# Four-stage graph kernel: statistics in two halves, x loaded at the end of stages, count turns spread over windows

## The chip, the cores and the metric

The kernel runs on one core of a Trainium2 chip. The metric is the device time of one execution in microseconds (us), the median of several runs. Profiled executions are separate from the timed runs. Five engines work side by side and wait for one another through semaphores: TensorE (PE, matrix products and transposes, with its weight loads as PEld), VectorE (DVE), ScalarE (ACT), GpSimd (POOL) and SyncE (SP, which issues DMA transfers; ACT and POOL can issue them too). PE runs at one of two clock levels, 1.2 and 2.4 GHz; the profile gives the granted clock as a share of the higher one.

## The reference, cut to what matters

x has 1024 rows of 512 numbers. Each of four layers adds to x what it computes from the layer norm of x:

```
def _layernorm(x, axis=-1, eps=1e-05):
    m = jnp.mean(x, axis=axis, keepdims=True)
    v = jnp.var(x, axis=axis, keepdims=True)
    return (x - m) / jnp.sqrt(v + eps)
...
    x = x + _L0_gnn_ref(_layernorm(x, axis=-1), edge_index, L0_gnn_weight, L0_gnn_bias)
    x = x + _L0_ffn_ref(_layernorm(x, axis=-1)[None], L0_ffn_gate_w, ...)[0]
    x = x + _L1_gnn_ref(_layernorm(x, axis=-1), L1_gnn_gate_W, ..., edge_index)
    x = x + _L1_ffn_ref(_layernorm(x, axis=-1)[None], L1_ffn_controller, L1_ffn_f1, L1_ffn_f2)[0]
```

The first layer is a graph convolution: a symmetric 0/1 adjacency matrix from 17408 edges, scaled by the roots of the degrees, times x @ weight. The second is a mixture of 16 experts of which each row takes two. The third is again on the graph: four experts with two layers each, sums over neighbours counted with multiplicity, two experts for each row. The fourth groups the rows by 16, chooses one row of a group for each of 64 sets, and runs a small network for each set.

## The kernel before, in words

The 1024 rows are eight tiles of 128 (`TT = 8`), the 512 columns four chunks (`DC = 4`). There are four stages, one function each: `stage_graph`, `stage_moe` (the mixture), `stage_sage` (the layers, with `sage_inputs` and `sage_layers`) and `stage_sets`. A stage is one or two blocks; within a block every engine has its own instruction list, written out by hand, and semaphores alone order the engines. At a block's end all engines wait for one another, so the slowest of them opens the next block.

Layer norm: `row_stats` (DVE) takes the statistics of a tile, `norm_stats` aggregates them for all tiles into mean and variance (`mv`), copies the variance into `var` and takes its inverse root in 13 small steps (`rsqrt_steps`), and `norm_tile` writes one normalised tile. `turn_tile` (PE) transposes a tile and `take_tile` (ACT) copies it out of PSUM into `xnT`.

The graph stage counts edges by products of one-hot codes. DVE writes `hot_code` (L407) into five slots, ACT writes `hot_lo` in blocks (`low_hots`), and PE multiplies them, ten products for each of 16 windows of 64 columns (L524); DVE adds each window into `exact` (`take_window`). Behind each window PE does one product of h = xn @ weight (`weigh`, L480). From window 12 on it also transposes finished tiles of counts (`turn_count`, L492: two halves of four transposes), for which ACT must first have copied the tile before out of PSUM (`take_sign`, which writes the signs, L585, and the count rows, L588). The rest of h follows the windows. When all signs are there DVE builds the adjacency (`adj`, L417) and the root of the degrees (`dinv`, L64 to L74), ACT scales h (L604), and PE multiplies (L551).

From the mixture on, x lives in DRAM (`x_dram`): POOL scatters each tile's result into it with an adding DMA. At the start of `sage_inputs` SP loads the eight tiles of x back (`load_x`, L85); then DVE takes statistics, root and norm of all eight tiles and after that the low parts of all eight (L1338), while PE turns the tiles and sums rows over neighbours (`sum_rows`, L1210: 16 products a tile, sources 0 to 3 and 4 to 7). At the end of `sage_layers` SP loads x again and DVE takes its statistics there; `stage_sets` starts with aggregation, root and norm, PE turns all eight tiles, and two products give the logits (L2124, one for each half of the rows), from which DVE chooses (`add_tie`, `choose`) and makes block masks (`block`).

## Time and profile before

| | |
|---|---|
| median of 3 timed runs | 1178.85 us |
| lowest and highest of them | 1178.68 and 1186.28 us |
| the profiled execution, its own time | 1192.72 us |
| span of the profiled execution | 1190.9 us |
| mean granted clock | 0.918 |
| busy: PE, PEld, DVE, ACT, POOL | 84%, 65%, 52%, 43%, 17% of the span |

The busy shares are averages over four stages that differ. What a change in one stage is worth is read from that stage's own order of time: which engine's wait ends last there, and what releases it.

### The profile page before, as it was taken

The page shows a single profiled execution, that of the slowest core. Times are in us where ns is not written, and L with a number is a line of the kernel's source. Part 1 is how long each engine was busy: PE and PEld are TensorE (multiplying, and loading weights), DVE is VectorE, ACT ScalarE, POOL GpSimd, SP SyncE. Part 2 cuts the span into 40 slices and gives each one's busy share as a digit, 9 for nine tenths or more (in the row PEclk, how much of TensorE's full clock was granted, in tenths as well). Part 3 has the DMA queues.
Part 4 walks back from the last instruction along what each step waited for, and adds up shares of the span by engine and source line. Part 5 has one row for each costly group of instructions (what it writes and reads, how often), then busy time and mean ns, then how long its engine had stood idle before and what let it go on. Part 6 is the DMA issues. An engine that isn't in the chain of part 4 may idle for free. (4 is left out here: it accounts for less than half of the span.)

```text
span 1190.9 us, 18365 instructions
## 1 busy us (share of the span) xinstructions
PE 1002.6 (84%) x5424; PEld 778.7 (65%) x5425; DVE 619.9 (52%) x1471; ACT 512.2 (43%) x993; POOL 198.8 (17%) x257
## 2 busy tenths in 40 slices
PE   2787974889999898997097979979997999774898
PEld 1334551878898787886075758858885888662664
DVE  7784845665667575675454633333233324226535
ACT  6964601664656564564131233233233323222643
POOL 3000000222233222222000022112301320230100
PEclk9897986899999998999598989999998999896999
DMA  3002029696779999592211244434433542245221
GB/s 119 1 2 106 36 94 328 221 304 201 229 243 288 325 252 329 165 273 40 81 71 53 80 137 129 111 110 125 102 102 115 134 97 80 53 106 217 72 89 53
DMA packets 73797, 168.92 MB, mean 142 GB/s; under 512 B 7872, under 2 KB 8272, under 8 KB 73232
## 3 DMA queue, kind: packets, MB, share of 16 engines
q1 hardware_dynamic: 61040, 134.19, 33.6%
q0 software_dynamic: 12704, 34.06, 12.9%
q8 instruction: 29, 0.48, 0.2%
q14 instruction: 24, 0.20, 0.0%
HBM read 137.99 MB, written 30.24 MB: 141 GB/s over the span
## 5 line engine op out<-in xcount | busy, mean ns | idle before, releaser
L1058 PEld LDWEIGHTS ps_h<-rowsT,w_sb 128*128 128x128 f32 x1536 | 178.0, 195 | 3.5 <-issue 1.4
L1058 PE MATMUL ps_h<-rowsT,w_sb 128*128 128x128 f32 x1536 | 178.3, 278 | 1.0 <-ACT rowsT L1078 1.0
L117 PE MATMUL ps_y<-w_hl,hT_hl 128*128 128x512 f32 x576 | 148.7, 414 | 15.2 <-DVE hT_hl L1165 14.7
L117 PEld LDWEIGHTS ps_y<-w_hl,hT_hl 128*128 128x128 f32 x576 | 109.9, 196 | 47.0 <-DVE hT_hl L1165 22.5
L117 PE MATMUL ps_f<-w_hl,meanT 128*128 128x512 f32 x384 | 97.6, 406 | 2.5 <-DVEq L1766 2.5
L117 PE MATMUL ps_f<-w_hl,xnT 128*128 128x512 f32 x384 | 92.5, 390 | 0.0
L117 PEld LDWEIGHTS ps_f<-w_hl,meanT 128*128 128x128 f32 x384 | 75.1, 197 | 18.7 <-issue 2.9
L1128 DVE TENSOR_TENSOR w_hl<-w_sb,w_hl 128x1024 fp32r<-128x1024 f32 x64 | 75.4, 1220 | 14.6 <-ACT w_hl L1084 14.6
L117 PEld LDWEIGHTS ps_f<-w_hl,xnT 128*128 128x128 f32 x384 | 72.6, 189 | 15.2
L1675 ACT ACTIVATE h<-h 128x512 f32<-128x512 f32 x32 | 20.2, 632 | 133.8 <-DVE h L1778 133.8
L1102 ACT ACTIVATE hT<-ps_h,b1T 128x128 f32<-128x128 f32 x192 | 54.4, 365 | 52.7 <-PE ps_h L1058 52.4
L1084 ACT ACTIVATE w_hl<-w_sb 128x1024 fp32r<-128x1024 f32 x64 | 63.8, 1046 | 21.1 <-DMA w_sb<-in_L_ffn_w 21.0
L1842 PE MATMUL ps_g<-countT,aT 128*128 128x512 f32 x272 | 69.4, 400 | 0.0
L117 PE MATMUL ps_z<-w_hl,hT 128*128 128x512 f32 x204 | 63.3, 452 | 5.6 <-DVE hT L1801 5.6
L407 DVE TENSOR_SCALAR hot_code<-iota,ends 128x512 f16<-128x512 f16 x160 | 46.3, 349 | 25.0 <-PE ps_c L524 23.3
L1842 PEld LDWEIGHTS ps_g<-countT,aT 128*128 128x128 f32 x272 | 50.2, 189 | 11.1
L524 PE MATMUL ps_c<-hot_code,hot_lo 128*128 128x512 f16 x160 | 46.1, 433 | 8.9 <-DVE hot_code L407 5.8
L1613 POOL DMA_INDIRECT h_rows<-h_dram,index_h x21 | 27.1, 1289 | 154.8 <-POOLq L1657 141.9
L117 PEld LDWEIGHTS ps_z<-w_hl,hT 128*128 128x128 f32 x204 | 42.4, 218 | 16.0 <-DVE hT L1801 7.2
L117 PE MATMUL ps_z<-w_hl,mT 128*128 128x512 f32 x204 | 51.8, 402 | 0.0
L994 POOL COPY index<-rowlist 128x1 uint32 x24 | 11.9, 496 | 215.7 <-ACT shares L1076 215.7
L1257 DVE TENSOR_TENSOR w_hl<-x,w_hl 128x2048 fp32r<-128x2048 f32 x16 | 36.6, 2290 | 18.3 <-ACT w_hl L1251 11.1
(388 smaller groups left out, 1617.3 us busy)
## 6 DMA issues: line engine op xcount, KB each, us to landing
w_sb<-in_L_ffn_w SPq DMA_DIRECT2D x16, 2048.0 KB, 8.7
w_sb<-in_L_ffn_w SPq DMA_DIRECT2D x32, 1024.0 KB, 11.2
h_dram<-h SPq DMA_DIRECT2D x32, 257.0 KB, 3.1
x<-in_L_gnn_Wl SPq DMA_DIRECT2D x8, 1024.0 KB, 6.0
x<-in_L_gnn_Wr SPq DMA_DIRECT2D x8, 1024.0 KB, 5.5
f_sb<-in_L_ffn_f SPq DMA_DIRECT2D x2, 4096.0 KB, 14.6
count_dram<-count_rows SPq DMA_DIRECT2D x8, 512.0 KB, 2.6
affine<-in_L_ffn_b SPq DMA_DIRECT2D x16, 256.0 KB, 8.2
```

What stands on the lines that cost most here:

```text
L117: ins = pe.matmul(ps, left(a, i), right(b, i), start=start and u == 0, stop=stop and u == len(terms) - 1, **kw)
L407: dve.tensor_scalar(hot_code[:, i % G, :], iota_16[:, :], ends[:, 1, bass.ds(first + i, 1)], float(-WN * w), ALU.subtract, ALU.is_equal).t ...
L524: pe.matmul(ps_c[:, w % 2, :], low_hot(first, i), hot_code[:, i % G, :], start=i == 0, stop=True, skip_group_check=True).then_inc(slots_fr ...
L994: pool.tensor_copy(index[:, :], rowlist[:, bass.ds(following, 1)]).then_inc(index_ready, 1)
L1058: ins = pe.matmul(ps_h[:, f, :], w1_sb[:, b, c, f * P:(f + 1) * P], rowsT[:, c, :], start=c == 0, stop=c == DC - 1)
L1084: act.activation(w2_hl[:, b, 0, quarter(i), :], w2_sb[:, quarter(i), :], ACT.Copy).then_inc(w2_high, 1)
L1102: ins = act.activation(hT[:, f, :], ps_h[:, f, :], ACT.Gelu, bias=b1T[:, bass.ds(e * FC + f, 1)])
L1128: dve.tensor_tensor(w2_hl[:, b, 1, quarter(i), :], w2_sb[:, quarter(i), :], w2_hl[:, b, 0, quarter(i), :].bitcast(F32), ALU.subtract).then ...
L1257: dve.tensor_tensor(hl[:, 1, part, :], st.x[:, 0:DC, :], hl[:, 0, part, :].bitcast(F32), ALU.subtract).then_inc(ly.w_ready, 1)
L1613: pool.indirect_dma_start(out=out, out_offset=None, in_=dram, in_offset=bass.IndirectOffsetOnAxis(ap=index[:, :], axis=0)).then_inc(arrive ...
L1675: act.activation(h32[:, u % 2, 0:D], h32[:, u % 2, 0:D], ACT.Relu).then_inc(f_ready, 1)
L1842: ins = pe.matmul(ps_g[:, :], aT[:, 0, s, :], rows_of(part, s), start=s == 0 and part == 0, stop=s == TT - 1 and part == 1, skip_group_che ...
```

## The change

- `norm_stats` and `x_stats` take a range of tiles; the root reads the variance from `mv`, and the copy into `var` is gone.
- `load_x` takes a part: SP loads the even tiles and ACT the odd ones. Both do so at the end of the block before, behind the wait for the last scatter, in the mixture as well as in the layers.
- `sage_inputs` and `stage_sets` take statistics, root and norm of four tiles and then of the other four; in `sage_inputs` the low parts of four tiles stand behind each half, and PE does the first halves of the neighbour sums of tiles 0 and 1 in a row. In `stage_sets` PE and ACT follow by halves, the statistics come out of the layers' block, and some low parts stand later in DVE's list.
- `stage_graph`: the four products of h tile 0 go ahead of the windows; one count tile is turned behind each of the windows 11 to 15, and the last three stand between threes of h products. ACT's list follows.

PE's list at the end of the windows in the graph stage (L480 and L479 are products of h, L492 and L491 transposes of counts, L524 and L526 the last count product), before:

```order
L524 MATMUL ps_c<-hot_code,hot_lo 128x512
L480 MATMUL ps_m<-wgt,xnT 128x512
L492 MATMUL ps_t<-ident,exact 128x128 x8
L480 MATMUL ps_m<-wgt,xnT 128x512 x4
L492 MATMUL ps_t<-ident,exact 128x128 x8
L480 MATMUL ps_m<-wgt,xnT 128x512 x12
L551 MATMUL ps_m<-h_hl,adj 128x512 x48
```

and with the change:

```order
L526 MATMUL ps_c<-hot_code,hot_lo 128x512
L479 MATMUL ps_m<-wgt,xnT 128x512
L491 MATMUL ps_t<-ident,exact 128x128 x8
L479 MATMUL ps_m<-wgt,xnT 128x512 x3
L491 MATMUL ps_t<-ident,exact 128x128 x8
L479 MATMUL ps_m<-wgt,xnT 128x512 x3
L491 MATMUL ps_t<-ident,exact 128x128 x8
L479 MATMUL ps_m<-wgt,xnT 128x512 x3
L491 MATMUL ps_t<-ident,exact 128x128 x8
L479 MATMUL ps_m<-wgt,xnT 128x512 x3
L553 MATMUL ps_m<-h_hl,adj 128x512 x48
```

Turns 6 and 7 were behind the last window with four and twelve h products after them; now turns 4 to 7 are there, with three h products behind each. The windows 12 to 14 had two turns each; 11 to 15 have one.

PE's list at the start of `sage_inputs` (transposes of tiles 0 and 1, then neighbour sums; the rows with `rest` are in a branch that is taken only where counts are too large), before:

```order
L1416 MATMUL ps_t<-ident,xn 128x128 x8
L1210 MATMUL ps_a<-xn_hl,countT 128x512 x14
L1202 COMPARE_AND_BRANCH
L1206 MATMUL ps_a<-xn_hl,rest 128x512 x16
L1202 UNCONDITIONAL_BRANCH
L1210 MATMUL ps_a<-xn_hl,countT 128x512 x2
L1416 MATMUL ps_t<-ident,xn 128x128 x4
L1210 MATMUL ps_a<-xn_hl,countT 128x512 x8
```

and with the change:

```order
L1424 MATMUL ps_t<-ident,xn 128x128 x8
L1218 MATMUL ps_a<-xn_hl,countT 128x512 x22
L1210 COMPARE_AND_BRANCH
L1214 MATMUL ps_a<-xn_hl,rest 128x512 x16
L1210 UNCONDITIONAL_BRANCH
L1218 MATMUL ps_a<-xn_hl,countT 128x512 x2
L1424 MATMUL ps_t<-ident,xn 128x128 x8
L1218 MATMUL ps_a<-xn_hl,countT 128x512 x6
```

The first eight products of tile 1 moved ahead of the second half of tile 0.

DVE's list there, from the last step of the root on (L108 normalises, L1338 and L1346 make low parts), before:

```order
L74 SCALAR_TENSOR_TENSOR rstd<-tmp,rstd 128x8
L108 TENSOR_SCALAR xn<-x,mv,rstd 128x512 x8
L1338 TENSOR_TENSOR xn_hl<-xn,xn_hl 128x512 x8
L1341 TENSOR_TENSOR gw_hl<-gw,gw_hl 128x4x4
L1344 TENSOR_SCALAR inv<-deg_in 128x8
```

and with the change, from the last step of the first half's root:

```order
L74 SCALAR_TENSOR_TENSOR rstd<-tmp,rstd 128x4
L108 TENSOR_SCALAR xn<-x,mv,rstd 128x512 x4
L1346 TENSOR_TENSOR xn_hl<-xn,xn_hl 128x512 x4
L79 BN_STATS stats<-x 128x6 x4
L101 BN_AGGR mv<-stats 128x2 x4
L64 TENSOR_SCALAR half<-mv 128x4
```

The statistics and the root of the second four tiles stand behind the low parts of the first four.

The diff, cut to its core:

```diff
@@ -81,11 +81,11 @@
 
-def load_x(sp, st):
+def load_x(eng, st, part):
 
-    for t in range(TT):
-        sp.dma_start(st.x[:, t, :], st.x_dram[t * P:(t + 1) * P, :]).then_inc(st.x_in[t // 2], 16)
+    for t in range(part, TT, 2):
+        eng.dma_start(st.x[:, t, :], st.x_dram[t * P:(t + 1) * P, :]).then_inc(st.x_in[t // 2], 16)
 
 
-def x_stats(dve, step, st, number):
+def x_stats(dve, step, st, number, first=0, end=TT):
 
-    for t in range(TT):
+    for t in range(first, end):
         if t % 2 == 0:
@@ -96,9 +96,9 @@
 
-def norm_stats(dve, step, st):
+def norm_stats(dve, step, st, first=0, end=TT):
 
-    for t in range(TT):
+    these = slice(first, end)
+    for t in range(first, end):
         ins = dve.bn_aggr(st.mv[:, t, :], st.stats[:, t, :])
     step(ins)
-    step(dve.tensor_copy(st.var[:, :], st.mv[:, :, 1]))
-    rsqrt_steps(dve, step, st.rstd[:, :], st.var[:, :], LN_EPS, st.half[:, :], st.tmp[:, :])
+    rsqrt_steps(dve, step, st.rstd[:, these], st.mv[:, these, 1], LN_EPS, st.half[:, these], st.tmp[:, these])
 
@@ -145,3 +145,2 @@
         self.mv = sb("mv", [P, TT, 2])
-        self.var = sb("var", [P, TT])
         self.rstd = sb("rstd", [P, TT])
@@ -497,2 +496,5 @@
                 pe.wait_ge(w_in, 32)
+                pe.wait_ge(lohi_ready, 1)
+                for c in range(DC):
+                    weigh(0, c)
                 pe.wait_ge(consts, 2)
@@ -525,17 +527,17 @@
                                   skip_group_check=True).then_inc(slots_free, 1)
-                    weigh(w // DC, w % DC)
                     if w >= 12:
-                        for t in ((0, 1), (2, 3), (4, 5), (6,))[w - 12]:
-                            pe.wait_ge(window_taken, 2 * t + 2)
-                            turn_count(t)
+                        pe.wait_ge(h_ready, 1)
+                    weigh(1 + w // DC, w % DC)
+                    if w >= 11:
+                        pe.wait_ge(window_taken, 2 * (w - 11) + 2)
+                        turn_count(w - 11)
 
-                for c in range(DC):
-                    pe.wait_ge(h_ready, 1)
-                    weigh(4, c)
-                pe.wait_ge(window_taken, NW)
-                turn_count(TT - 1)
-                for m in range(5, TT):
+                for i in range(3 * DC):
+                    m = 5 + i // DC
                     pe.wait_ge(h_ready, m - 3)
-                    for c in range(DC):
-                        weigh(m, c)
+                    weigh(m, i % DC)
+                    if i % 3 == 2 and i < 9:
+                        t = 5 + i // 3
+                        pe.wait_ge(window_taken, 2 * t + 2)
+                        turn_count(t)
 
@@ -574,5 +576,2 @@
                     take_tile(act, ps_t, st, t, xnT_ready, xnT_turned)
-                for k in range(4, EC // LB):
-                    low_hots(k)
-
                 def take_h(m):
@@ -591,11 +590,13 @@
 
-                for m in range(3):
-                    take_h(m)
-                for t in range(TT - 1):
+                for k in range(4, EC // LB):
+                    if k == 10:
+                        take_h(0)
+                    low_hots(k)
+                take_h(1)
+                take_h(2)
+                for t in range(TT):
                     take_sign(t)
-                for m in range(3, 5):
-                    take_h(m)
-                take_sign(TT - 1)
-                for m in range(5, TT):
-                    take_h(m)
+                    if t in (0, 4, 5, 6):
+                        take_h(max(3, t))
+                take_h(TT - 1)
                 act.wait_ge(dinv_ready, 1)
@@ -982,2 +983,6 @@
 
+                    _, n, last = expert(sp, EX // 2 - 1, 1)
+                    sp.wait_ge(y_moved, (last + n + 2) * 16)
+                    load_x(sp, st, 0)
+
                 @block.gpsimd
@@ -1120,2 +1125,5 @@
                                                ).then_inc(copied, 1)
+                    _, n, last = expert(act, EX // 2 - 1, 1)
+                    act.wait_ge(y_moved, (last + n + 2) * 16)
+                    load_x(act, st, 1)
 
@@ -1315,3 +1323,2 @@
             def _(sp):
-                load_x(sp, st)
                 sp.dma_start(gw[:, :, :], gate_w.rearrange("(c p) e -> p c e", p=P)).then_inc(loaded, 16)
@@ -1331,10 +1338,11 @@
                 step = kit.dve_chain.on(dve)
-                x_stats(dve, step, st, 1)
-                norm_stats(dve, step, st)
-                for t in range(TT):
-                    norm_tile(dve, st, xn, t).then_inc(xn_ready, 1)
-                for t in range(TT):
-                    dve.wait_ge(high_ready, t + 1)
-                    dve.tensor_tensor(xn_hl[:, 1, t, :], xn[:, t, :], xn_hl[:, 0, t, :].bitcast(F32), ALU.subtract
-                                      ).then_inc(low_ready, 1)
+                for first in (0, TT // 2):
+                    x_stats(dve, step, st, 1, first, first + TT // 2)
+                    norm_stats(dve, step, st, first, first + TT // 2)
+                    for t in range(first, first + TT // 2):
+                        norm_tile(dve, st, xn, t).then_inc(xn_ready, 1)
+                    for t in range(first, first + TT // 2):
+                        dve.wait_ge(high_ready, t + 1)
+                        dve.tensor_tensor(xn_hl[:, 1, t, :], xn[:, t, :], xn_hl[:, 0, t, :].bitcast(F32),
+                                          ALU.subtract).then_inc(low_ready, 1)
                 dve.wait_ge(gate_copied, GW_HIGH)
@@ -1444,2 +1452,5 @@
                 turn(xn[:, 1, :], XN(1))
+                for t in range(2):
+                    sum_rows(pe, ps_a[:, t, :], st, xn_hl, t, many, rest, rest_in, rest_used, t + 1,
+                             low_ready if t == 0 else None, range(0, TT // 2))
                 for t in range(TT):
@@ -1449,4 +1460,5 @@
                         turn(xn[:, 2 * t, :], XN(2 * t))
-                    sum_rows(pe, ps_a[:, t % 2, :], st, xn_hl, t, many, rest, rest_in, rest_used, t + 1,
-                             low_ready if t == 0 else None, range(0, TT // 2))
+                    if t >= 2:
+                        sum_rows(pe, ps_a[:, t % 2, :], st, xn_hl, t, many, rest, rest_in, rest_used, t + 1,
+                                 None, range(0, TT // 2))
                     if 1 <= t < 4:
@@ -1599,3 +1611,3 @@
                 sp.wait_ge(z_moved, (first + tiles + 1) * 16)
-                load_x(sp, st)
+                load_x(sp, st, 0)
 
@@ -1708,3 +1720,5 @@
                         split_high(act, st, ly, w1, 4 * e + 4)
-                    over_tiles(act, e, tile)
+                    tiles, first = over_tiles(act, e, tile)
+                act.wait_ge(z_moved, (first + tiles + 1) * 16)
+                load_x(act, st, 1)
 
@@ -1824,3 +1838,2 @@
                     over_tiles(dve, e, tile)
-                x_stats(dve, step, st, 2)
 
@@ -2026,5 +2039,7 @@
                 step = kit.dve_chain.on(dve)
-                norm_stats(dve, step, st)
-                for t in range(TT):
-                    norm_tile(dve, st, st.xn, t).then_inc(xn_ready, 1)
+                for first in (0, TT // 2):
+                    x_stats(dve, step, st, 2, first, first + TT // 2)
+                    norm_stats(dve, step, st, first, first + TT // 2)
+                    for t in range(first, first + TT // 2):
+                        norm_tile(dve, st, st.xn, t).then_inc(xn_ready, 1)
                 dve.wait_ge(consts, 1)
@@ -2075,8 +2090,6 @@
 
-                for t in range(4):
-                    low(t)
                 add_tie(0)
                 choose(0)
-                low(4)
-                low(5)
+                for t in range(4):
+                    low(t)
                 add_tie(1)
@@ -2085,2 +2098,4 @@
                 block(1)
+                low(4)
+                low(5)
                 short_mask(0)
@@ -2118,5 +2133,5 @@
                 pe.wait_ge(loaded, 16)
-                for t in range(TT):
-                    turn_tile(pe, ps_t, st, t, xn_ready, xnT_ready, xnT_turned)
                 for q in range(2):
+                    for t in range(q * TT // 2, (q + 1) * TT // 2):
+                        turn_tile(pe, ps_t, st, t, xn_ready, xnT_ready, xnT_turned)
                     pe.wait_ge(xnT_ready, (q + 1) * TT // 2)
@@ -2205,6 +2220,7 @@
             def _(act):
-                for t in range(TT):
-                    take_tile(act, ps_t, st, t, xnT_ready, xnT_turned)
-                for t in range(TT):
-                    act.activation(xn_hl[:, 0, t, :], st.xn[:, t, :], ACT.Copy).then_inc(high_ready, 1)
+                for first in (0, TT // 2):
+                    for t in range(first, first + TT // 2):
+                        take_tile(act, ps_t, st, t, xnT_ready, xnT_turned)
+                    for t in range(first, first + TT // 2):
+                        act.activation(xn_hl[:, 0, t, :], st.xn[:, t, :], ACT.Copy).then_inc(high_ready, 1)
                 for t in range(TT):
```

## Rows read from the trace of the kernel before

**Rows 1.** Busy time by engine and granted clock (PEclk), two stretches of the graph stage

```profile
36.00:41.60 5.60, 5.33 (x12) 2.14 (x13) 4.40 (x15) 5.54 (x16) 0.00 (x0) 0.55 0.00 0
...
99.90:111.10 11.20, 8.54 (x28) 4.25 (x28) 3.82 (x11) 4.26 (x13) 0.00 (x0) 0.65 0.23 94
```

**Rows 2.** PE in order of time, graph stage: start, length, line, operation, count, wait

```profile
79.51 2.62 PE L524 MATMUL ps_c<-hot_code,hot_lo 128*128 128x512 f16 x10 [0.40 <-DVE hot_code L407]
...
83.38 2.55 PE L524 MATMUL ps_c<-hot_code,hot_lo 128*128 128x512 f16 x10 [0.39 <-DVE hot_code L407]
...
86.63 1.04 PE L492 MATMUL ps_t<-ident,exact 128*128 128x128 f32 x8
89.65 1.06 PE L492 MATMUL ps_t<-ident,exact 128*128 128x128 f32 x8 [1.98 <-ACT count_rows L588]
...
111.14 4.45 PE L524 MATMUL ps_c<-hot_code,hot_lo 128*128 128x512 f16 x10 [0.72 <-issue]
...
121.80 10.47 PE L480 MATMUL ps_m<-wgt,xnT 128*128 128x512 f32 x24
134.73 12.59 PE L551 MATMUL ps_m<-h_hl,adj 128*128 128x512 f32 x48 [2.46 <-DVE h_hl L427]
```

**Rows 3.** ACT in order of time, graph stage

```profile
87.27 1.09 ACT L585 ACTIVATE sign<-ps_t 128x512 f16<-128x512 f32 x2 [3.64 <-PE ps_t L492]
...
132.30 0.60 ACT L580 ACTIVATE h<-ps_m 128x512 f32<-128x512 f32 x1 [2.83 <-PE ps_m L480]
133.00 5.01 ACT L604 ACTIVATE h_hl<-h,dinv 128x512 fp32r<-128x512 f32 x8
```

**Rows 4.** DVE in order of time, graph stage

```profile
126.65 1.22 DVE L417 SCALAR_TENSOR_TENSOR adj<-exact,sign 128x1024 fp32r<-128x1024 f32 x1
...
130.53 0.17 DVE L74 SCALAR_TENSOR_TENSOR dinv<-tmp,dinv 128x8 f32<-128x8 f32 x1
```

**Rows 5.** The variance copy on DVE: count, shortest/median/longest ns, first and last start

```profile
L102 DVE COPY var<-mv x4: 170/260/1543, 19.3 to 1083.8; 128x8 f32<-128x8 f32 x4
```

**Rows 6.** POOL and PE near the start of the graph stage

```profile
13.88 6.92 POOL L300 MEMSET exact<- 128x8192 f32 x1 [9.03 <-DVE lohi L352]
...
32.93 1.56 PE L512 MATMUL ps_c<-hot_code,hot_lo 128*128 128x512 f16 x5 [2.42 <-DVE hot_code L388]
```

**Rows 7.** SP and POOL where the mixture stage ends

```profile
577.17 3.65 SPq L85 DMA_DIRECT2D x<-x_dram  x8
...
577.20 0.13 POOL L1326 IOTA iota_i<- 128x4 int32 x1 [4.51 <-POOLq L963]
```

**Rows 8.** DVE in order of time, start of the layers' inputs

```profile
580.52 1.28 DVE L79 BATCH_NORM_STATS2 stats<-x 128x6 f32<-128x512 f32 x2 [13.79 <-DMA x<-x_dram]
...
590.47 3.74 DVE L108 TENSOR_SCALAR xn<-x,mv,rstd 128x512 f32<-128x512 f32 x8
594.12 4.90 DVE L1338 TENSOR_TENSOR xn_hl<-xn,xn_hl 128x512 fp32r<-128x512 f32 x8
```

**Rows 9.** Waits there: us in total, times, longest

```profile
DVE stats L79 <- DMA x<-x_dram: 15.1, 3, 13.8
```

**Rows 10.** PE in order of time, start of the layers' inputs

```profile
594.86 6.70 PE L1210 MATMUL ps_a<-xn_hl,countT 128*128 128x512 f32 x16 [1.37 <-DVE xn_hl L1338]
...
604.05 2.10 PE L1210 MATMUL ps_a<-xn_hl,countT 128*128 128x512 f32 x8
```

**Rows 11.** Busy time and granted clock (PEclk) where the sets stage starts

```profile
1083.00:1094.50 11.50, 6.32 (x33) 4.99 (x33) 8.38 (x36) 3.96 (x7) 2.64 (x9) 0.59 0.91 335
```

**Rows 12.** POOL and DVE where the layers end and the sets start

```profile
1072.96 0.18 POOL L1665 COPY index_a<-gathered 128x1 uint32 x1 [3.80 <-DMA x_dram<-x,index_z]
...
1087.24 3.74 DVE L108 TENSOR_SCALAR xn<-x,mv,rstd 128x512 f32<-128x512 f32 x8
```

**Rows 13.** PE in order of time, start of the sets stage

```profile
1094.48 7.08 PE L2124 MATMUL ps_w<-xnT,ctl 128*64 128x512 f32 x16
...
1103.40 2.11 PE L2149 MATMUL ps_w<-block_mask,xn_hl 128*128 128x512 f32 x8 [1.44 <-DVE block_mask L2071]
```

4 lines of the change are left out of this document (2 added, 2 removed).

## The prediction, made before the change was run

> **What bounds the kernel now.** The page comes first, for the busy shares (the table above): TensorE (PE) is far ahead of the other engines, so time is lost only where PE waits or runs at the lower of its clock levels. I then read the granted clock stretch by stretch, and in each stretch with a wait or a low clock PE's own order of time, to see which engine it waits for.
>
> In the graph stage two things are to be seen. A window of ten count products comes every 3.87 us while nothing else stands between windows (79.51 to 83.38) [rows 2]. From window 12 on PE turns two finished count tiles behind each window. The first turn takes 1.04 us, but the second begins 3.02 us after it (86.63 to 89.65), with PE idle for 1.98 us until ACT has copied the first one out [rows 2]. The stall repeats behind the next two windows, the clock falls (0.65 of full over 99.9 to 111.1, that is, mostly the 1.2 GHz level instead of 2.4) [rows 1], and window 15 begins only at 111.14 and takes 4.45 us [rows 2]. After it the last copy of h ends at 132.9 and only then ACT can scale h at 133.00 [rows 3]; PE begins the adjacency product at 134.73 [rows 2].
>
> At the end of the mixture stage every engine waits for POOL, whose queue goes idle for 4.51 us before the next stage's first instruction. SP issues the x loads only after that, at 577.17 [rows 7]. DVE waits for x three times, 15.1 us, 13.8 of them for the first pair [rows 9], takes the first statistics at 580.52, normalises at 590.47 and makes the low parts from 594.12 to 599.02 [rows 8]. PE's first neighbour sum runs beside these low parts, 16 products in 6.70 us, ending at 601.56 [rows 10].
>
> **The count turns, graph stage.** From window 11 on each window now carries one turn, and what is left of the h products (12 of them) stands in threes between the last three turns. ACT needs 3.02 us from one turn to the next. A window with a turn takes 3.87 + 1.04 = 4.9 us, and three h products with a turn 3 x 0.87 + 1.04 = 3.65 us (24 rows in 10.47 us are 12 products of 0.87) [rows 2]. Both are longer than 3.02, so PE no longer waits for ACT. Window 11 starting at 79.51 as before, window 15 starts at 79.51 + 4 x 4.9 = 99.1 and ends at 101.7 with its 2.6 us. Then come the last h product beside it (0.87), turn 4 (1.04) and three groups of 3.65: turn 7 ends at 114.6 and starts at 113.5. ACT had the sign tile 1.73 us after a turn's start (87.27 + 1.09 - 86.63) [rows 2, 3], so at 115.2; DVE's last adjacency tile and the 13 steps of the root took 4.05 us together (126.65 to 130.53 + 0.17) [rows 4], so 119.3. The last three h products end at 117.2 and ACT's copy of h (0.60) at about 118 [rows 3]: not late. So h is scaled at 119.3 instead of 133.00: **13.7 us gained**. Bounds: 10 if the loads of PE's registers add a microsecond per window with a turn, 16 if a turn hides in the wait of 0.40 that each window now has [rows 2].
>
> What was before the windows also moves. The four products of h tile 0 go ahead of them: 4 x 0.87 = 3.5 us, of which 2.42 lie in a wait of PE for DVE's first codes [rows 6], so the windows start between 0 and 1.1 later; I take 0.6, the middle. Against this stands the clock: the first window and its step take 5.6 us at 0.55 [rows 1] instead of 3.87, 1.7 us more, and a PE that is busy through the old wait should keep 2.4 GHz. Net 1.1 gained, from -1.1 to +2.2. The copy of h tile 0 that ACT takes between its one-hot blocks (0.60) [rows 3] costs nothing as long as these blocks run ahead of the windows; otherwise 0.6.
>
> **The copy of the variance** goes in all four stages. It took 170 to 260 ns, and 1543 the first time, at 19.3 [rows 5]. That one ends at 20.84, when POOL's memset of the counts ends too (13.88 + 6.92 = 20.80) [rows 6]: it waited. The first step of the root now reads the same strided column at the same moment. It either waits in the copy's place (gain 0.2) or does not (1.5). The nearest row is the copy itself, so 0.2, and 0.2 more for the mixture stage. The Trainium skill, page "SBUF — State Buffer", section "Who interferes with whom", says that copies and tensor-scalar forms alike can take the port pair that VectorE shares with GpSimd and then wait out the other's instruction. By that rule the step waits as the copy did (0.2 here); by its contrary the sum would be 1.3 larger.
>
> **x for the layers.** SP and ACT now issue four loads each as soon as the last scatter has landed, under POOL's 4.51 us: at about 572.7 instead of 577.17 [rows 7]. First data came 3.35 us after the issue (577.17 to 580.52) [rows 7, 8], so x is there when the stage opens at 577.2. The issues themselves take 3.65 / 8 = 0.46 us each [rows 7]; the 1.8 us of either queue lie under POOL's wait, and nothing is queued behind ACT's. DVE's path: before, 9.95 us from the first statistics to the first normalised tile (580.52 to 590.47), less 15.1 - 13.8 = 1.3 of waits [rows 8, 9], is 8.65 for eight tiles and one root. Half of the tiles saves 4 x 0.64 of statistics and, as an estimate, 0.3 of aggregation: 5.8. With four tiles normalised (4 x 0.47) and four low parts (4 x 0.61) [rows 8] a half takes 10.1 us, so both end at 577.2 + 20.2 = 597.4 against 599.02: a second root costs 2.5, the loads give back 4.7. PE does the first halves of sums 0 and 1 meanwhile. Sum 0 can end two products (0.42 each) after the last low part, at 598.2. Sum 1 needs two low steps of xnT after a few small steps (some 2 us, an estimate from the 0.61 steps), a turn and its second half, 2.10 us: 602.1 against 604.05 + 2.10 = 606.15 [rows 10]. PE has no wait after that, so **4.0 us gained**. Bounds: 2.5, if POOL's wait grows or the second halves run at 0.42 per product, and 5.
>
> **x for the sets.** DVE's statistics leave the end of the layers, so the barrier goes by POOL: 1072.96 + 0.18 + 4.51 = 1077.7 [rows 7, 12] instead of 1083.0 [rows 11]. A half here takes 5.8 + 1.9 = 7.7 us: first half at 1085.4, second at 1093.1. Before, all tiles were normalised at 1087.24 + 3.74 = 1090.98 [rows 12]: four come 3.7 us earlier, four 2.1 later. What PE needs after the last tile was 3.5 us of turns (1090.98 to 1094.48) and 7.08 of logits, now half of these: 1093.1 + 3.5 + 3.5 = 1100.1 against 1101.56 [rows 13], a gain of 1.5 at best. But DVE's block mask, for which PE waited 1.44 us before 1103.40 [rows 13], now has two low parts (1.2 us) behind it and ahead of the second choice, on which the next turn of the mask hangs. So I take **0**. Bounds: +1.5, and -3.5 if the first logits fall wholly into the low clock (0.59 over this stretch [rows 11]), since half of 7.08 then takes twice as long.
>
> **Sum.** 13.7 + 1.1 + 0.4 + 4.0 + 0 = 19.2 us. The profiled execution took 1192.72 us (span 1190.9 and 1.8 around it), so it should become 1173.5. The median of the runs shown is 1178.85, 13.9 less. All terms are waits and orders of instructions, so I carry them over whole: 1159.7.
>
> **Rivals.** (a) *The clock takes part back.* With h early, PE idles from about 117.2 to 121.0 before the adjacency product, 3.8 us instead of 2.46 [rows 2], and again before the sets. If it comes back at 1.2 GHz, the first 16 products take 0.42 instead of 12.59 / 48 = 0.26 us each [rows 2, 10], 2.5 us, and the sets lose 3.5: gain 13.2, 1165.7. For it speaks that a PE half idle did fall [rows 1]; against it that the wait of 2.46 did not bring it down. The Trainium skill, page "TensorE: Matmul & The Clock Gate", section "HAM oscillation — how this bites in real kernels", says that idle gaps between groups of products bring the throttle back for the work after them; that is this rival, with the same 1165.7. (b) *The loads are hidden anyway or the barrier stretches*: issuing on ACT and SP lets the barrier come later by what it saved, and the layers gain nothing: 15.2, 1163.7. Against it, POOL alone ends the wait [rows 7]. (c) *The turns are spread but the end is not earlier*: ACT's copies or the register loads cost some 1.5 us per step, and half the graph term goes: 1166.5. (d) *Slower*: the spread turns keep PE too little busy and the whole stretch from window 11 runs at 1.2 GHz. A window then takes 4.45 [rows 2], plus doubled 1.74 and 2.08 and 0.40 = 8.7: window 15 would end at 118.8, turn 7 start at 142.4, h be scaled at 148.2, 15.2 us later than now. With 4.4 gained elsewhere that is +10.8: 1189.6. It decides once some two thirds of the stretch are at the low level, since between 13.7 gained and 15.2 lost the other 5.5 us are used up there. Against it, the plain windows ran with PE waiting only 0.40 of 3.87 us [rows 2].
>
> **How the numbers follow.** Forecast 0.62; (a) 0.15, (b) 0.10, (c) 0.10, (d) 0.03. The range takes in (a) to (c) and the outer bounds together with some microseconds by which the phase of the clock shifts in the stages that don't change: 1152 to 1168. A change of 1% (11.8 us) is about what this kernel's runs can tell from none: faster by more 0.87, within it 0.11, slower 0.02.
>
> **What the profile after would show.** Right: one turn behind each of windows 11 to 15 with no wait on ACT's copies, ACT scaling h near 119 us, x loads issued before POOL's wait ends and the first statistics without a wait, sum 0 of the layers in two pieces. Wrong: PE waiting for ACT between turns, a granted clock near 0.5 between 80 and 120, a barrier later than POOL's wait, or first logits of the sets at twice their length.

## The result and the profile after

The changed kernel takes 1164.57 us (median of 4 runs, 1160.58 to 1165.66) against 1180.67 us for the kernel before on the same chip: ratio 0.985, interval 0.9807 to 0.9893. By the medians it is 16.1 us faster; the interval reaches from 12.6 to 22.8. The profiled execution took 1164.51 us, its span 1162.8.

Busy time and granted clock (PEclk) of the changed kernel in four stretches of the graph stage, which answer to [rows 1] (length; busy us and number of rows of PE, PEld, DVE, ACT, POOL; clock; DMA share; GB/s):

```profile
36.00:41.60 5.60, 4.64 (x16) 1.64 (x16) 4.58 (x17) 5.54 (x15) 0.00 (x0) 1.00 0.01 3
79.11:99.00 19.89, 18.69 (x89) 9.61 (x89) 14.73 (x51) 9.45 (x25) 0.00 (x0) 1.00 0.20 81
99.00:111.00 12.00, 12.00 (x51) 6.85 (x51) 11.44 (x24) 8.21 (x21) 0.00 (x0) 1.00 0.33 135
119.00:123.00 4.00, 4.00 (x10) 2.89 (x11) 4.00 (x7) 4.00 (x7) 0.00 (x0) 0.57 0.00 0
```

Where the clock was at 0.55 and 0.65 before, it is at 2.4 GHz (1.00) here, and from 99 to 111 us PE is busy without a gap. Only behind PE's wait for the adjacency does it fall (0.57 over 119 to 123). The whole stretch from window 11 to the adjacency product, before and with the change:

```profile
79.51:134.73 55.22, 43.80 (x157) 21.47 (x157) 31.65 (x91) 23.11 (x57) 0.00 (x0) 0.88 0.19 77
```

```profile
79.11:118.28 39.17, 33.95 (x148) 17.96 (x149) 30.67 (x91) 22.22 (x56) 0.00 (x0) 1.00 0.26 108
```

It is 16.05 us shorter. PE idles 6.2 us less (5.22 instead of 11.42; the three stalls of 1.98 us made 5.9) and is busy 9.85 us less: 3.5 of these are the four products of h that now stand ahead of the windows, the rest is clock. PE, DVE and ACT in order of time, the rows that answer to [rows 2 to 4]:

```profile
87.84 2.48 PE L526 MATMUL ps_c<-hot_code,hot_lo 128*128 128x512 f16 x10 [0.38 <-issue]
...
91.01 1.04 PE L491 MATMUL ps_t<-ident,exact 128*128 128x128 f32 x8
92.37 2.48 PE L526 MATMUL ps_c<-hot_code,hot_lo 128*128 128x512 f16 x10 [0.33 <-issue]
...
101.17 2.74 PE L479 MATMUL ps_m<-wgt,xnT 128*128 128x512 f32 x6
103.75 1.04 PE L491 MATMUL ps_t<-ident,exact 128*128 128x128 f32 x8
...
110.65 1.04 PE L491 MATMUL ps_t<-ident,exact 128*128 128x128 f32 x8
...
111.28 1.08 ACT L584 ACTIVATE sign<-ps_t 128x512 f16<-128x512 f32 x2 [0.70 <-PE ps_t L491]
...
116.29 0.17 DVE L74 SCALAR_TENSOR_TENSOR dinv<-tmp,dinv 128x8 f32<-128x8 f32 x1
...
116.55 5.01 ACT L605 ACTIVATE h_hl<-h,dinv 128x512 fp32r<-128x512 f32 x8 [1.65 <-DVEq L422]
...
118.28 13.10 PE L553 MATMUL ps_m<-h_hl,adj 128*128 128x512 f32 x48 [4.02 <-DVE h_hl L426]
```

No turn waits for ACT any more; ahead of these windows stand 0.33 and 0.38 us of PE's own issue. A window with a turn takes 4.53 us (87.84 to 92.37; the four of them 4.15 to 4.71), a three of h products with its turn 3.45 (103.75 to 107.20). ACT scales h at 116.55 instead of 133.00, and the adjacency product begins at 118.28 instead of 134.73.

The root's first step on DVE by line (count, shortest/median/longest ns, first and last start), in the place of the copy of [rows 5]:

```profile
L64 DVE TENSOR_SCALAR half<-mv x6: 169/170/1546, 19.3 to 1060.5; 128x4 f32<-128x4 f32 x4, 128x8 f32<-128x8 f32 x2
```

The copy is gone, and the step behind it waits in its place: 1546 ns at 19.3 us, beside POOL's memset (13.88 to 20.80 us, as before), where the copy had taken 1543.

All engines in order of time where the mixture ends and the layers' inputs start, which answers to [rows 7 to 10]:

```profile
553.46 1.76 SPq L85 DMA_DIRECT2D x<-x_dram  x4
553.46 1.81 ACTq L85 DMA_DIRECT2D x<-x_dram  x4
...
558.27 0.13 POOL L1333 IOTA iota_i<- 128x4 int32 x1 [4.51 <-POOLq L964]
558.30 2.47 DVE L79 BATCH_NORM_STATS2 stats<-x 128x6 f32<-128x512 f32 x4 [10.50 <-PEq L964]
...
563.68 1.92 DVE L108 TENSOR_SCALAR xn<-x,mv,rstd 128x512 f32<-128x512 f32 x4
...
566.35 5.65 PE L1218 MATMUL ps_a<-xn_hl,countT 128*128 128x512 f32 x16
...
575.12 2.49 DVE L1346 TENSOR_TENSOR xn_hl<-xn,xn_hl 128x512 fp32r<-128x512 f32 x4
...
575.86 3.28 PE L1218 MATMUL ps_a<-xn_hl,countT 128*128 128x512 f32 x8 [3.86 <-DVE xn_hl L1346]
...
580.45 2.10 PE L1218 MATMUL ps_a<-xn_hl,countT 128*128 128x512 f32 x8
```

POOL's wait of 4.51 us is unchanged and still opens the stage; the loads are issued 4.8 us ahead of it, and DVE waits for the stage, not for x. Neighbour sum 1 ends 24.3 us behind POOL's first instruction (558.27 to 582.55); before it was 28.95 (577.20 to 606.15).

The start of the sets stage, which answers to [rows 12, 13], and the clock there, which answers to [rows 11]:

```profile
1050.36 0.14 POOL L2018 IOTA tie_i<- 64x16 int32 x1 [5.08 <-POOLq L1586]
...
1060.94 5.63 PE L2139 MATMUL ps_w<-xnT,ctl 128*64 128x512 f32 x8 [0.69 <-ACT xnT L174]
...
1062.96 1.92 DVE L108 TENSOR_SCALAR xn<-x,mv,rstd 128x512 f32<-128x512 f32 x4
...
1069.75 3.65 PE L2139 MATMUL ps_w<-xnT,ctl 128*64 128x512 f32 x8 [0.69 <-ACT xnT L174]
...
1075.23 2.14 PE L2164 MATMUL ps_w<-block_mask,xn_hl 128*128 128x512 f32 x8 [1.44 <-DVE block_mask L2086]
```

```profile
1050.40:1066.50 16.10, 9.37 (x24) 4.49 (x24) 14.48 (x56) 4.46 (x8) 2.54 (x9) 0.55 0.78 309
```

The barrier goes by POOL, as predicted, but POOL's queue is idle for 5.08 us ahead of it, where the prediction took the 4.51 of the mixture's end. The first half of the logits takes 5.63 us, the second 3.65: the first lies in the low clock, and PE's turns of tiles 4 to 7, whose input was complete at 1064.88, stand behind it.

### The profile page after: what moved, and what is told of

Read it like the earlier page. It is cut to its first block and busy times, and to the rows that moved or that the text cites. A ratio compares the mean times of both kernels' runs of the same rounds, so it can differ in the third digit from the quotient of the medians.

```text
span 1162.8 us, 18411 instructions
## 1 busy us (share of the span) xinstructions
PE 992.1 (85%) x5424; PEld 773.5 (67%) x5425; DVE 619.5 (53%) x1493; ACT 511.7 (44%) x993; POOL 198.9 (17%) x257
## 3 DMA queue, kind: packets, MB, share of 16 engines
q10 hardware_dynamic: 1152, 2.10, 0.5%
## 5 line engine op out<-in xcount | busy, mean ns | idle before, releaser
L117 PE MATMUL ps_y<-w_hl,hT_hl 128*128 128x512 f32 x576 | 147.0, 410 | 14.8 <-DVE hT_hl L1173 14.3
L1136 DVE TENSOR_TENSOR w_hl<-w_sb,w_hl 128x1024 fp32r<-128x1024 f32 x64 | 75.4, 1220 | 14.2 <-ACT w_hl L1089 14.2
L1687 ACT ACTIVATE h<-h 128x512 f32<-128x512 f32 x32 | 20.2, 632 | 133.6 <-DVE h L1792 133.6
L1089 ACT ACTIVATE w_hl<-w_sb 128x1024 fp32r<-128x1024 f32 x64 | 63.8, 1047 | 20.2 <-DMA w_sb<-in_L_ffn_w 20.2
L117 PEld LDWEIGHTS ps_z<-w_hl,hT 128*128 128x128 f32 x204 | 41.5, 213 | 15.7 <-DVE hT L1815 7.1
L526 PE MATMUL ps_c<-hot_code,hot_lo 128*128 128x512 f16 x160 | 40.8, 387 | 7.8 <-DVE hot_code L406 6.4
```

What stands on the lines that cost most here:

```text
L117: ins = pe.matmul(ps, left(a, i), right(b, i), start=start and u == 0, stop=stop and u == len(terms) - 1, **kw)
L526: pe.matmul(ps_c[:, w % 2, :], low_hot(first, i), hot_code[:, i % G, :], start=i == 0, stop=True, skip_group_check=True).then_inc(slots_fr ...
L1089: act.activation(w2_hl[:, b, 0, quarter(i), :], w2_sb[:, quarter(i), :], ACT.Copy).then_inc(w2_high, 1)
L1136: dve.tensor_tensor(w2_hl[:, b, 1, quarter(i), :], w2_sb[:, quarter(i), :], w2_hl[:, b, 0, quarter(i), :].bitcast(F32), ALU.subtract).then ...
```

## The experiments

All are timed against the kernel before. The table gives the ratio with its interval, and from each run's trace the length in us of five stretches, worked out from the starts of PE's rows (and of POOL's first row of the layers' inputs): start to the adjacency product; first to last of the mixture (PE's first product there to POOL's first row of the next stage); from that row to the end of the 32nd neighbour product (sum 1); from there to the end of PE's last turns in the layers; from there to the first block mask product. Two stretches are left out: from the adjacency product to the mixture (36.4 to 38.2 us) and the rest of the sets (87.5 us, 89.6 with the sets whole).

| kernel | ratio | to adjacency | mixture | inputs | layers | sets |
|---|---|---|---|---|---|---|
| before | | 134.73 | 406.05 | 28.95 | 456.24 | 41.01 |
| before, again | 1.0017 (1.0003 to 1.0032) | 133.82 | 396.34 | 29.03 | 455.68 | 41.12 |
| changed | 0.985 (0.9807 to 0.9893) | 118.28 | 402.93 | 24.27 | 452.19 | 40.49 |
| changed, again | 0.9866 (0.9836 to 0.9896) | 119.29 | 402.57 | 24.34 | 455.91 | 40.35 |
| turns alone | 0.9859 (0.9831 to 0.9888) | 118.40 | 399.64 | 28.25 | 452.00 | 41.08 |
| turns back | 0.9976 (0.9957 to 0.9995) | 134.75 | 397.44 | 25.14 | 452.79 | 40.62 |
| turns early | 0.9818 (0.9799 to 0.9837) | 117.66 | 396.65 | 24.93 | 452.46 | 40.73 |
| layers whole | 0.9854 (0.9828 to 0.9881) | 118.42 | 403.12 | 23.83 | 456.30 | 40.23 |
| layers' load late | 0.9872 (0.9847 to 0.9898) | 118.81 | 401.59 | 27.91 | 453.65 | 38.30 |
| sets whole | 0.9882 (0.9854 to 0.9909) | 118.24 | 405.17 | 25.04 | 453.99 | 40.99 |
| h 0 late | 0.9889 (0.9866 to 0.9913) | 120.60 | 400.49 | 24.44 | 456.20 | 40.36 |
| wait filled | 0.9863 (0.9839 to 0.9888) | 118.28 | 403.60 | 24.27 | 452.28 | 40.40 |
| early turns alone | 0.9893 (0.987 to 0.9916) | 117.77 | 402.55 | 28.86 | 451.96 | 41.00 |
| early and whole | 0.9821 (0.9795 to 0.9848) | 116.94 | 399.13 | 23.84 | 456.18 | 40.47 |

Two things are to be read off first. The kernel before against itself gives 1.0017 with an interval that leaves out 1: a difference under some 0.3% says nothing. And the mixture, in which no product was moved, takes anything from 396 to 406 us, the layers 452 to 456; the two traces of before alone span the whole width of the mixture. Its length goes with its mean granted clock: 401.6 to 406.0 us in the traces at 0.920 to 0.933, 396.3 to 402.6 in those at 0.936 to 0.944. Timed runs of one kernel differ in the same way: of the six of the turns alone the shortest three (1160.6 to 1161.1 us) have a mean granted clock of 0.935, the others (1166.7 to 1169.4) of 0.928 to 0.933. A median of some six runs therefore carries an uncertainty of a few us, which its interval shows.

### Is the profile of before typical, and what are the turns worth alone?

> The kernel before, unchanged, profiled a second time. Theory 1 (the turns' waits and what follows them are the cost): the adjacency product again begins near 134.7 us, with PE's 1.98 us waits behind windows 12 to 14 and a granted clock near 0.65 between 100 and 111. Theory 2 (the profile shown was an unlucky one: its clock fell in the graph stage and the median's does not): the waits are there, but no low clock between 99 and 116, the adjacency product begins near 129 and the span is nearer 1180 than 1191.

Granted clock and PE's third stalled turn in the second trace of before:

```profile
34.00:41.00 7.00, 5.22 (x13) 1.97 (x13) 4.92 (x16) 6.94 (x19) 0.00 (x0) 0.53 0.00 0
...
79.00:99.00 20.00, 14.60 (x61) 6.98 (x60) 11.07 (x35) 7.23 (x19) 0.00 (x0) 0.91 0.13 54
99.00:118.00 19.00, 14.54 (x60) 7.76 (x61) 9.37 (x25) 8.46 (x24) 0.00 (x0) 0.82 0.27 111
```

```profile
107.54 1.07 PE L492 MATMUL ps_t<-ident,exact 128*128 128x128 f32 x8 [1.98 <-ACT count_rows L588]
```

The three stalls of 1.98 us and the low clock come again, at other windows (0.91 and 0.82), and the adjacency product begins at 133.82. So theory 2 falls: the graph stage shown was typical. Its span near 1180 us did come, but from another stage: of the 11.0 us by which the first profile's span was longer (1190.9 against 1179.9), 9.7 lie in the mixture (406.05 against 396.34).

The kernel before with only the changes of `stage_graph`:

```diff
+                for c in range(DC):
+                    weigh(0, c)
...
-                    weigh(w // DC, w % DC)
+                    weigh(1 + w // DC, w % DC)
+                    if w >= 11:
...
+                        turn_count(w - 11)
...
-                for m in range(3):
-                    take_h(m)
...
+                take_h(1)
+                take_h(2)
```

> The kernel before with only the graph stage of the change (h tile 0 ahead of the windows, one turn a window, the last turns between threes). Theory 1: the adjacency product begins near 118.3 us as in the whole change, and the median falls by about 16 us. Theory 2: it also begins near 118.3, but the median falls by only 10 to 11 us, since a usual run of before has no low clock there.

The adjacency product begins at 118.40; the ratio of 0.9859 is 16.6 us, from 13.2 to 19.9. That is theory 1's number, and within its interval the whole gain of the change.

The changed kernel was then run again. Had the layers' inputs kept their gain to the end, it was expected 4 to 5 us under the turns alone, otherwise level with them. It came out level: 15.9 us under before (12.3 to 19.4), beside 16.6.

The changed kernel with these lines put back:

> The changed kernel with the graph stage of before: what is left is x loaded at the ends of stages, halves, and the variance copy gone. If the terms of the layers and the sets add up as the two traces show them (4.7 and 0.5 us), the median is 5 us under before. Rival: what the layers gain is given back later or hidden, and the median is within 1.5 us of before.

2.8 us under before, from 0.6 to 5.1: between the expectation and its rival, telling neither apart, and no larger than the 0.3% by which before differed from itself. The stretch itself does gain: 25.14 against 29.0 in the inputs.

### What the layers' inputs gain, and from which part

x loaded in the stage again, by both queues, halves kept:

```diff
-                    _, n, last = expert(sp, EX // 2 - 1, 1)
-                    sp.wait_ge(y_moved, (last + n + 2) * 16)
-                    load_x(sp, st, 0)
...
             def _(sp):
+                load_x(sp, st, 0)
```

> The changed kernel with x for the layers loaded at the start of the layers' inputs, still half by SP and half by ACT; halves kept. If the early load is what gives the gain, neighbour sum 1 ends 3.3 us later (27.6 us behind the barrier instead of 24.3), with the barrier where it is; if halves alone give it, the sum ends within 1 us of 24.3. If the early loads hold the barrier up, it comes earlier here by up to 1 us.

```profile
556.76 1.76 SPq L85 DMA_DIRECT2D x<-x_dram  x4
...
556.79 0.13 POOL L1326 IOTA iota_i<- 128x4 int32 x1 [4.51 <-POOLq L964]
...
560.19 2.62 DVE L79 BATCH_NORM_STATS2 stats<-x 128x6 f32<-128x512 f32 x4 [13.81 <-DMA x<-x_dram]
...
577.88 3.29 PE L1210 MATMUL ps_a<-xn_hl,countT 128*128 128x512 f32 x8 [3.73 <-DVE xn_hl L1339]
```

The sum ends 27.91 us behind the barrier instead of 24.3: the early loads give 3.6 us. Beside before (28.99, mean of two traces), the halves with two queues and without the copy thus give 1.1 us when the load is late. POOL's wait is 4.51 in both, so issuing from SP and ACT did not move the barrier.

Statistics to low parts for all eight tiles at once, loads early:

```diff
-                for first in (0, TT // 2):
-                    x_stats(dve, step, st, 1, first, first + TT // 2)
...
+                x_stats(dve, step, st, 1)
+                norm_stats(dve, step, st)
```

> The changed kernel with statistics, root, norm and low parts of the layers' inputs for all eight tiles at once; loads and PE's order as changed. From rows of the changed kernel the low parts end 2.4 us earlier but PE's first transposes come 4 us later. Theory of the prediction (the loads give the gain, the second root costs 2.5 us): neighbour sum 1 ends within 1 us of the changed kernel's 24.3 us behind the barrier, or before it. Rival (the halves give the gain, since PE starts early): it ends 2 us or more later, near 26.5.

```profile
559.11 0.13 POOL L1333 IOTA iota_i<- 128x4 int32 x1 [4.51 <-POOLq L964]
...
570.85 4.90 DVE L1345 TENSOR_TENSOR xn_hl<-xn,xn_hl 128x512 fp32r<-128x512 f32 x8
...
571.59 8.62 PE L1218 MATMUL ps_a<-xn_hl,countT 128*128 128x512 f32 x24 [1.37 <-DVE xn_hl L1345]
...
580.84 2.10 PE L1218 MATMUL ps_a<-xn_hl,countT 128*128 128x512 f32 x8
```

DVE's low parts end 16.6 us behind the barrier (575.75) instead of 19.3 (577.61), so the second root does cost DVE 2.7 us. But PE starts its sums 4.4 us later (12.5 behind the barrier against 8.1) and ends them 0.4 to 0.5 us earlier (23.83 against 24.27 and 24.34). Over all traces the inputs take 23.83 and 23.84 us whole and 24.27 to 25.14 by halves, with the loads early. The rival, that the halves give the gain, falls: beside the early loads they cost some tenths of a us or more.

### The sets

PE's turns and logits and DVE's statistics to norm for all eight tiles at once, with x still loaded early:

```diff
-                for q in range(2):
-                    for t in range(q * TT // 2, (q + 1) * TT // 2):
-                        turn_tile(pe, ps_t, st, t, xn_ready, xnT_ready, xnT_turned)
+                for t in range(TT):
+                    turn_tile(pe, ps_t, st, t, xn_ready, xnT_ready, xnT_turned)
+                for q in range(2):
```

> The changed kernel with statistics, root, norm, turns and logits of the sets for all eight tiles at once; x still loaded early and its statistics in this stage. From durations of the changed kernel's rows the last tile is normalised 2.6 us earlier, but 3.5 us of turns and 7.1 of logits follow it instead of half of each. Expected: the first block mask product begins within 1 us of the changed kernel's (24.9 us behind the barrier). Rival: the halves gain 3.5 us, which then shows as 3.5 us later here.

```profile
1070.44 7.08 PE L2138 MATMUL ps_w<-xnT,ctl 128*64 128x512 f32 x16
...
1080.43 2.51 PE L2163 MATMUL ps_w<-block_mask,xn_hl 128*128 128x512 f32 x8 [2.52 <-DVE block_mask L2085]
...
1084.49 3.78 PE L2163 MATMUL ps_w<-block_mask,xn_hl 128*128 128x512 f32 x8
```

The stretch to the first block mask product is 40.99 us, 0.5 to 0.6 more than with halves, as expected. Here the logits run at full clock, but PE's wait of 2.52 us follows and the block products come at the low one (3.78 instead of 2.11 us), so the rest takes 86.5 instead of 84.4 us. One row of the kernel with the late load shows what the halves give when their logits are not in the low clock:

```profile
1064.35 3.65 PE L2133 MATMUL ps_w<-xnT,ctl 128*64 128x512 f32 x8 [0.69 <-ACT xnT L174]
```

The first logits take 3.65 us instead of 5.63, and the stretch is 38.30, 2.1 us less than in the two traces of the changed kernel. That is the exception: in the other eight traces with halves the first logits take 5.3 to 5.7 us.

### The start of the graph stage, and PE's new wait

The products of h follow the windows from tile 0 on, and the last turns stand between fours:

```diff
-                for c in range(DC):
-                    weigh(0, c)
...
-                    weigh(1 + w // DC, w % DC)
+                    weigh(w // DC, w % DC)
...
-                    if i % 3 == 2 and i < 9:
-                        t = 5 + i // 3
+                    if i % 4 == 3 and i < 12:
+                        t = 5 + i // 4
```

> The changed kernel without h tile 0 ahead of the windows: the products of h follow the windows as before, one a window from tile 0 on, and the last turns stand between fours instead of threes. If the early products keep the clock up at the start, the granted clock falls to near 0.55 around 36 to 41 us here, the windows 1 to 11 come some 1.5 us later, and the adjacency product begins near 119 to 120 us instead of 118.3. If their place is worth nothing, it begins at 117.5 to 118.3 with a full clock at the start.

```profile
34.00:41.00 7.00, 5.22 (x13) 1.99 (x13) 5.18 (x16) 6.94 (x20) 0.00 (x0) 0.53 0.00 0
```

```profile
112.91 1.04 PE L491 MATMUL ps_t<-ident,exact 128*128 128x128 f32 x8
...
120.60 4.62 PE L549 MATMUL ps_m<-h_hl,adj 128*128 128x512 f32 x14 [3.22 <-DVE h_hl L426]
```

The clock falls at the start (0.53; of ten traces with h 0 ahead of the windows seven have 1.00 there and three 0.78 to 0.80). The first product of a window begins 0.9 to 1.0 us earlier here (32.72, beside 33.65 and 33.74 in the two traces of the changed kernel), since no product of h stands ahead of it; by the first turn of counts the low clock has taken this back (82.92, beside 82.39 and 83.35). So ahead of the turns the early products gain nothing that is clear of the scatter. The adjacency product begins 1.3 to 2.3 us later, because the four products that no longer stand in PE's early wait lie between the last turns instead; turn 7 starts at 112.91, not 110.65 or 111.66.

This kernel also parts the stalls from the clock, since its PE does the same 157 rows from window 11 on as before. From there to the adjacency product it takes 41.02 us (79.58 to 120.60), 37.42 of them busy, at a clock of 1.00; before took 55.22, 43.80 of them busy, at 0.88 (54.40 and 42.49 at 0.91 in the second trace). So of 14.2 us 6.4 are clock and 7.8 waits; beside the second trace it is 5.1 of 13.4. In all eleven traces with one turn a window the clock is 1.00 from 79 to 111 us; in the three with two turns a window it is 0.65 to 0.91 from 99 to 111.

Four more products in the wait before the adjacency product, into a bank that nothing reads:

```diff
+                for c in range(DC):
+                    pe.matmul(ps_c[:, 1, :], st.ident[:, :], wgt[:, c, :], start=c == 0, stop=c == DC - 1)
```

> The changed kernel with four more products of PE (3.5 us, into a bank that nothing reads, so the result is the same) in its 4 us wait before the adjacency product. If that wait is what brings the clock down after it and sets how the clock falls in the mixture, the low level near 120 us is gone, the stretch from the adjacency product to the mixture's first product is 36.4 instead of 36.8 to 38.2 us, the mixture to its end takes 396 to 398 us instead of 401.6 to 405.2, and the median falls by 4 us. If the mixture's clock goes its own way, only the first 0.5 to 1.5 us are gained.

```profile
118.28 12.56 PE L555 MATMUL ps_m<-h_hl,adj 128*128 128x512 f32 x48 [0.58 <-DVE h_hl L426]
```

The first 48 products take 12.56 us instead of 13.10. Elsewhere they take 12.55 (layers' load late) to 14.06 (turns alone) behind waits of 4.01 or 4.02 us, and 12.54 to 13.85 behind 3.13 or 3.14 (the three kernels with early turns): the time behind the wait varies by up to 1.5 us. The mixture stays at 403.60, where 396 to 398 were expected if the wait set its clock, and the ratio is that of the changed kernel. Filling the wait did not shorten the mixture.

### Turns still earlier

ACT ends its one-hot blocks at 77 us and then waited 6.05 us for the first turn, so the turns can begin at window 10:

```diff
-                    if w >= 11:
-                        pe.wait_ge(window_taken, 2 * (w - 11) + 2)
-                        turn_count(w - 11)
+                    if w >= 10:
+                        pe.wait_ge(window_taken, 2 * (w - 10) + 2)
+                        turn_count(w - 10)
...
-                    if i % 3 == 2 and i < 9:
-                        t = 5 + i // 3
+                    if i % 3 == 2 and i < 6:
+                        t = 6 + i // 3
```

> The changed kernel with the count turns one window earlier (windows 10 to 15, then two between threes of h products). ACT has ended its one-hot blocks at 77 us and waits 6 us for the first turn, so nothing should wait: turn 7 starts near 107.2 instead of 110.65. If the chain of signs, adjacency and root sets the adjacency product, that begins 3.4 us earlier (near 114.9); if the last copy of h then ends last, 1.5 us earlier (near 116.8). Rival: the first turn delays window 11 by more than it takes away later, no gain.

```profile
108.34 1.04 PE L491 MATMUL ps_t<-ident,exact 128*128 128x128 f32 x8
...
110.33 1.22 DVE L416 SCALAR_TENSOR_TENSOR adj<-exact,sign 128x1024 fp32r<-128x1024 f32 x1
...
111.80 1.22 DVE L416 SCALAR_TENSOR_TENSOR adj<-exact,sign 128x1024 fp32r<-128x1024 f32 x1
...
115.67 0.17 DVE L74 SCALAR_TENSOR_TENSOR dinv<-tmp,dinv 128x8 f32<-128x8 f32 x1
...
117.66 12.54 PE L553 MATMUL ps_m<-h_hl,adj 128*128 128x512 f32 x48 [3.13 <-DVE h_hl L426]
```

Turn 7 starts 2.3 us earlier, the adjacency product only 0.6. Neither end named was the bound: DVE now makes its adjacency tiles without a wait, one every 1.47 us (110.33 to 111.80), and its root ends at 115.84 instead of 116.46. The ratio of 0.9818 is more than that, 21.5 us. Two further kernels tell whether it lasts, one with only the early turns on the kernel before, one with early turns, early loads and the layers' inputs whole:

> The kernel before with only the graph stage, turns from window 10 on. Beside the version with all of the change and these turns it tells what x at the ends of stages and the halves are worth in the whole: if the 4.7 us of the layers' inputs stay in the end, its median lies 4 to 5 us above that version (about 21 us under before), so 16 us under before; if they are given back, 19 to 21 us under before.

> The changed kernel with the turns from window 10 on and the layers' inputs for all eight tiles at once. From the two versions alone: 0.5 us less in the layers' inputs, and as early turns alone otherwise, 21 us under before. If the low time of early turns was chance in the mixture's clock, only 17 us under before.

Early turns alone give 12.7 us (0.9893, from 10.0 to 15.4), less than either number expected and less than the turns alone (0.9859) although the adjacency product begins 0.6 us earlier; with the loads 21.5 and, the layers' inputs whole, 21.2 us (0.9821, from 18.0 to 24.3). So the two versions with early turns and early loads have the lowest ratios here, though their intervals overlap with those of the changed kernel. Between early turns with and without the loads and halves lie 8.8 us, of which the stretches of inputs and sets show 4.2 (28.86 to 24.93 and 41.00 to 40.73). In the two traces most of the rest lies in the mixture, 402.55 against 396.65, which the loads are not known to change.

### What moves in the mixture

Its granted clock is one part: 0.92 in the first trace of before (406.05 us) and 0.94 in the second (396.34), with PE busy 351.18 and 343.11 us there, which is 8.1 of the 9.7 us. The other part, by the waits, is weights that land late; no run tests it. Waits in the mixture (us in total, times, longest) of the second trace of before and of the second of the changed kernel:

```profile
PE ps_y L117 <- DVE hT_hl L1165: 12.6, 11, 2.5
```

```profile
PE ps_y L117 <- DVE hT_hl L1173: 16.5, 14, 3.0
```

In the second of them ACT waited 23.5 us in ten places for `w_sb`, an expert's weights, and 18.1 in eight in the first; ACT's split of the weights stands ahead of its part of `hT_hl` in its queue, so a late transfer can reach PE. Over all traces PE's wait here is 12.6 to 16.5 us and goes neither with the turns nor with the loads (14.7 and 12.6 in the traces of before, 14.3 and 16.5 in those of the changed kernel, 13.0 with early turns).

## Why the prediction was right

Faster was forecast, with 1159.7 us and 1152 to 1168; the median is 1164.57. The profiled span fell by 28.1 us where the sum had 19.2, the median by 16.1. The direction and the mechanism of the two large terms, turns and loads, were right. That the terms add up to about what the stretches show is in part luck: the turns gave more than was put down, the start and the loads less, and the second root cost less. The steps, one by one:

- **The count turns.** Forecast 13.7 us, and 1.1 for the start of the stage; the adjacency product begins 16.45 us earlier in the traces shown and 15.5 between the means of two traces each (134.28 and 118.79). The mechanism is the one named: no wait for ACT, one turn a window. Of the terms two were too long: a turn takes 0.87 us of PE's time where the next work follows at once (103.75 to 104.62), not 1.04, so a window with a turn takes 4.5 (four of them 17.97) instead of 4.9 and a three 3.45 instead of 3.65; turn 7 starts at 110.65, forecast 113.5. From the start of turn 7 to the adjacency product it took 7.63 us; the forecast had 7.5 (113.5 to 121.0).
- **The start.** Undoing it cost 1.3 to 2.3 us, beside a forecast of 1.1 and a bound of 2.2, but not for the reason given. The clock at the start did rise in most traces, and window 1 begins 1.1 us earlier in the trace shown (40.55 instead of 41.63), but window 11 only 0.4 (79.11 instead of 79.51); in the second traces both begin later than before (41.68 and 80.07, against 41.53 and 79.42). What the early products give are four products out of the tail, which the prediction had counted with the turns.
- **The copy.** 0.2 us, as forecast: the root's first step waits in the copy's place (1546 ns), and the first tile is normalised at 23.16 instead of 23.36. The row agrees here with the Trainium skill, page "SBUF — State Buffer", section "Who interferes with whom", by which forms of both kinds can wait out GpSimd's instruction.
- **x for the layers.** Forecast 4.0, measured 4.7 (28.99 to 24.31, means of two traces). Loads, barrier and POOL's wait went as said. The inner sum was off: the loads give 3.6 beside halves, not 4.7. The second root was put at 2.5, although the prediction's own halves (20.2 us) hold 3.0 more than the 17.2 of before without its waits; it costs DVE 2.7, but the end of the sum only 0.4 to 0.5 in the runs set side by side, because PE begins 4.4 us earlier on the first half.
- **x for the sets.** Forecast 0 with bounds +1.5 and -3.5; measured +0.65 (41.07 to 40.42). The named risk, the first logits in the low clock, is there: 5.63 us, 2 us more than where the clock was up. The barrier's 5.08 us were taken as 4.51.
- **Rival (a)**, the clock takes part back, is half true: behind PE's new wait the products take up to 1.5 us more than with the wait filled, not 2.5, and the sets lose nothing against before. (The row cited for it has PE busy for 8.54 of 11.20 us, which is not half idle.) After the wait of 4.02 us the clock was at 0.57 over 119 to 123, and with the wait filled the 48 products took 0.54 us less. This agrees with the Trainium skill, page "TensorE: Matmul & The Clock Gate", section "HAM oscillation — how this bites in real kernels", which says that idle gaps between groups of products bring the throttle back. In one of the six traces with that wait (layers' load late) the products took 12.55 us all the same. Rivals (c) and (d) did not happen: the whole graph term came, and no window from the eleventh on ran at the low level. Of (b) the barrier did not stretch, and the stretch gained 4.7; whether the gain reaches the end is open, as said below.
- **From the profile to the median.** This is the weak step. The terms were to carry over whole, so 19 us; the stretches that the change touches give 20.3 (15.5 + 4.7 + 0.65, less 0.5 from the adjacency product to the mixture's first product, 36.4 us before and 36.8 and 37.1 after), the median 16.1 and in the second comparison 15.7 (1184.71 to 1169.02). The first interval, 12.6 to 22.8, covers 20.3; the second, 12.3 to 19.4, does not, so some of the terms' gain is missing at the end. What separates the two profiles beyond the terms is the mixture and the layers (3.1 and 4.1 us here), which change by themselves by up to 10 and 4 us. The profile of before, 13.9 us over the median, was a long one. In the two others with the old graph stage, both within their timed runs, the mixture took 396.34 and 397.44 us, in the eleven with the new one 401.6 in the mean. Some 4 to 5 us longer would be about what is missing; so few traces do not show it.

Left open: whether the 4 us of the layers' inputs reach the end each time. Three comparisons give 0 (the changed kernel beside turns alone), 2.8 (turns back) and 8.8 us (early turns with and without), and the mixture's own changes are as large. Whether its length hangs on the moment at which the graph stage ends was not settled; filling PE's wait did not change it.

## What to carry to other kernels

Where one engine hands work to another piece by piece, lay out as much other work between two pieces as the slower engine takes for one; here three stalls of 1.98 us and the low clock around them were worth 13 to 14 us, and four products moved into an early wait 1.3 to 2.3 more, with no instruction removed. A load whose input has been ready for some microseconds belongs under the wait that ends the stage before; here it gave its stretch 3.6 us, where first data came 3.4 us after the issue. Before a term of a few microseconds is read from two profiles, profile the old kernel twice: an untouched stage may differ by more.

## What the runs showed that was not expected

The kernel before, profiled twice, differed by 9.7 us in one stage that nothing had touched (406.05 and 396.34 us), 8.1 of them busy time of PE at a lower granted clock. A turn of eight transposes holds PE for 0.87 us when products follow it, although its own row says 1.04. And halving a chain that cost DVE 2.7 us more moved PE's end by only 0.5.
